# Relative-position attention: queries laid out per table product, table columns read from the resident rows

### What is the reference?

```python
def _L0_attn_ref(x, Wq, bq, Wk, bk, Wv, bv, Wo, bo, rel_emb):
    ...
    rel = rel_emb[idx]                       # idx = r - l + (L - 1)
    qk = jnp.einsum('bhld,bhrd->bhlr', q, k) / np.sqrt(HEAD_DIM)
    qk = qk + jnp.einsum('bhld,lrd->bhlr', q, rel)
    att = jax.nn.softmax(qk, axis=-1)
    out = jnp.einsum('bhlr,bhrd->bhld', att, v)
    ...
```

### What was edited?

The masked queries for the table products are stored in the order in which a product reads them: group of positions, head, position, so a product's 32 or 64 columns are one contiguous run of a partition. Before, they were 16 runs (one for each head) of two or four numbers, 64 bytes apart. The output columns in the bank keep their stride. VectorE's two laying operations and ScalarE's copy of the row of maxima now write with strides. The windows, their copies, their semaphores and the wait on them are gone; TensorE loads its weights from the resident rows `RS`, which get a row 96 of ones.

```diff
-        pool.memset(self.RS[:], 0.0).then_inc(self.cleared, 1)
+        pool.memset(self.RS[0:RK], 0.0).then_inc(self.cleared, 1)
+        pool.memset(self.RS[RK:RK + 1], 1.0)
...
-        win = s.sb("table_windows", [RK + 1, QT, 2, WIN + 2], F16)
-        qr = s.sb("step_q_rel", [RK + 1, QT, NH, LB], F16)
-        q4 = s.sb("step_q_rel4", [RK, QT, NH, LB], F16)
+        qr = s.sb("step_q_rel", [RK + 1, QT, LB // 2, NH, 2], F16)
+        q4 = s.sb("step_q_rel4", [RK, QT, LB // 4, NH, 4], F16)
...
-            def windows(engine, n, u):
-                x = (S + 2 + (AHEAD - 1) * LB) - LB * (n % STEPS)
-                engine.dma_start(win[0:RK, u, :, 0:WIN], RS[0:RK, :, x:x + WIN]).then_inc(win_loaded[u], 16)
...
-                        x = rt * P + LB - 2 - j
-                        last = nc.tensor.matmul(cols[:, :, j:j + together], win[0:rows, u, form, x:x + P],
-                                                moving[0:rows, u, :, j:j + together],
+                        x = S + AHEAD * LB - LB * (n % STEPS) + rt * P - j
+                        last = nc.tensor.matmul(cols[:, :, j:j + together], RS[0:rows, form, x:x + P],
+                                                moving[0:rows, u, j // together],
                                                 start=False, stop=(j == LB - together))
...
-                        pe.wait_ge(win_loaded[u], 16 * t + 16)
...
-                pe.wait_ge(ones_set, 1)
...
-                    nc.scalar.copy(qr[RK:RK + 1, u, :, :],
-                                   pt[RK:RK + 1, 0, :].rearrange("p (h l) -> p h l", l=LB)).then_inc(row_ready, 1)
+                    nc.scalar.copy(qr[RK:RK + 1, u].rearrange("p j h m -> p h j m"),
+                                   pt[RK:RK + 1, 0, :].rearrange("p (h j m) -> p h j m", h=NH, m=2)).then_inc(row_ready, 1)
...
-                windows(act, 0, 0)
                 load_keys(act, 0, (3, 4, 5, 0, 1, 2))
-                for n in range(1, AHEAD):
-                    windows(act, n, n)
...
-                            if rt == 2:
-                                windows(act, n + AHEAD, (q + AHEAD) % QT)
...
-                pool.memset(win[RK:RK + 1, :, 0, :], 1.0).then_inc(ones_set, 1)
...
-                        groups(dst), groups(q_in),
+                        dst.rearrange("p j h m -> p h j m"), groups(q_in),
...
-            RS = g.sb("RS", [RK, 2, RW], F16)
+            RS = g.sb("RS", [RK + 1, 2, RW], F16)
```

More of the change, by code:

```diff
@@ L965, in relative_attention @@
         mid = s.sb("mid", [P, 2, 8, D], F32)
-        win = s.sb("table_windows", [RK + 1, QT, 2, WIN + 2], F16)
-        qr = s.sb("step_q_rel", [RK + 1, QT, NH, LB], F16)
-        q4 = s.sb("step_q_rel4", [RK, QT, NH, LB], F16)
+        qr = s.sb("step_q_rel", [RK + 1, QT, LB // 2, NH, 2], F16)
+        q4 = s.sb("step_q_rel4", [RK, QT, LB // 4, NH, 4], F16)
         qk = s.sb("step_q_key", [RK, QT, NH, LB], F16)
         laid = s.sem("step_laid")
-        ones_set = s.sem("ones_row_set")
-        win_loaded = [s.sem(f"window_loaded{u}") for u in range(QT)]
         raw_ready = s.sem("raw_ready")
@@ L1018, in _ @@
                 sp.sem_inc(q_loaded, 96)
-                for u in range(QT):
-                    sp.wait_ge(win_loaded[u], 16 * (NB + (u < AHEAD)))
             @block.tensor
@@ L1028, in keys, with table @@
                                          qk[0:RK, u, 2 * g:2 * g + 2, :], start=(g == 0), stop=False)
-                def table(bank, u, rt, form, moving, rows, together):
+                def table(bank, n, u, rt, form, moving, rows, together):
                     cols = bank.rearrange("p (h l) -> p h l", l=LB)
                     for j in range(0, LB, together):
-                        x = rt * P + LB - 2 - j
-                        last = nc.tensor.matmul(cols[:, :, j:j + together], win[0:rows, u, form, x:x + P],
-                                                moving[0:rows, u, :, j:j + together],
+                        x = S + AHEAD * LB - LB * (n % STEPS) + rt * P - j
+                        last = nc.tensor.matmul(cols[:, :, j:j + together], RS[0:rows, form, x:x + P],
+                                                moving[0:rows, u, j // together],
                                                 start=False, stop=(j == LB - together))
@@ L1042, in raw @@
                         pe.wait_ge(laid, n + 1)
-                        pe.wait_ge(win_loaded[u], 16 * t + 16)
                     pe.wait_ge(raw_free, RT * n + rt + 1)
                     keys(pm[:, rt % 2, :], b, u, rt)
-                    table(pm[:, rt % 2, :], u, rt, 1, q4, RK, 4).then_inc(raw_ready, 1)
+                    table(pm[:, rt % 2, :], n, u, rt, 1, q4, RK, 4).then_inc(raw_ready, 1)
                 def score(n, u, rt, b):
@@ L1052, in score @@
                     keys(pz[:, rt % 2, :], b, u, rt)
-                    table(pz[:, rt % 2, :], u, rt, 0, qr, RK + 1, 2).then_inc(score_ready, 1)
+                    table(pz[:, rt % 2, :], n, u, rt, 0, qr, RK + 1, 2).then_inc(score_ready, 1)
                 def turn(n, u):
```

### What did one profiled run look like?

The page is one execution under the profiler, slowest core; times in us unless marked ns, Lnnn a source line. Parts: engine busy times, 40 slices in busy tenths (PEclk is TensorE's granted clock), DMA queues, the critical chain, the costliest instruction groups (busy, mean ns, idle before and its releaser), DMA issues. The chain is left out here.

```text
span 2195.6 us, 82585 instructions
## 1 busy us (share of the span) xinstructions
PE 1858.6 (85%) x34824; PEld 1526.0 (70%) x34824; DVE 1485.0 (68%) x2883; ACT 1210.3 (55%) x2137; POOL 1151.5 (52%) x1009
## 2 busy tenths in 40 slices
PE   4998759999999999999832686999999617999998
PEld 3555449999999999999732454777778514666665
DVE  5776647777677777776654895989997684444444
ACT  3223317777777777777533666888885441233222
POOL 1222128888778888877600244777773031444443
PEclk8999859999999999999966897999999855999999
DMA  3000382111111111111210142111110220000001
GB/s 111 0 0 1 107 117 53 44 49 49 41 43 46 52 45 48 41 35 34 76 54 12 39 92 83 58 38 57 57 39 1 80 81 1 1 0 0 0 0 39
DMA packets 109518, 94.68 MB, mean 43 GB/s; under 512 B 65048, under 2 KB 85192, under 8 KB 109240
## 3 DMA queue, kind: packets, MB, share of 16 engines
q1 hardware_dynamic: 94372, 61.72, 10.5%
q10 hardware_dynamic: 14868, 28.78, 5.0%
HBM read 47.95 MB, written 14.75 MB: 29 GB/s over the span
## 5 line engine op out<-in xcount | busy, mean ns | idle before, releaser
L1178 POOL TENSOR_TENSOR rel_probs<-rel_prob_full,rel_probs 128x512 f16<-128x512 f32 x512 | 622.5, 1242 | 183.0 <-ACT rel_prob_full L1160 139.8
L1217 DVE TENSOR_TENSOR rel_top<-rel_max_ps,rel_top 128x512 f16<-128x512 f32 x458 | 313.1, 684 | 183.8 <-PE rel_max_ps L1035 183.0
L1157 ACT ACTIVATE rel_probs<-rel_score_ps 128x512 f16<-128x512 f32 x448 | 267.6, 597 | 204.9 <-PE rel_score_ps L1035 183.0
L1035 PE MATMUL rel_score_ps<-rel_step_q_rel,rel_table_windows 97*128 97x32 f16 x8192 | 334.1, 193 | 3.1 <-issue 3.1
L1160 ACT ACTIVATE rel_prob_full<-rel_score_ps 128x512 f32<-128x512 f32 x512 | 303.2, 592 | 7.4 <-PE rel_score_ps L1035 0.7
L1961 POOL TENSOR_TENSOR heads_probs<-heads_prob_full,heads_probs 128x512 f16<-128x512 f32 (+3 forms) x256 | 248.5, 992 | 104.0 <-DVE heads_probs L1994 63.7
L1035 PEld LDWEIGHTS rel_score_ps<-rel_step_q_rel,rel_table_windows 97*128 97x128 f16 x8192 | 285.3, 100 | 3.8 <-issue 3.8
L2297 POOL TENSOR_TENSOR gelu_parts<-gelu_full,gelu_parts 128x512 f16<-128x512 f32 x128 | 148.1, 1157 | 232.7 <-DVE gelu_parts L2313 232.7
L1027 PE MATMUL rel_max_ps<-rel_step_q_key,KT 96*128 96x64 f16 x4192 | 213.3, 194 | 24.3 <-DMA KT<-key_parts 22.2
L1988 DVE TENSOR_TENSOR heads_biased<-heads_ps,heads_toeplitz 128x512 f32<-128x512 f32 (+3 forms) x384 | 197.8, 542 | 42.1 <-PE heads_ps L1880 40.9
L1035 PE MATMUL rel_max_ps<-rel_step_q_rel,rel_table_windows 96*128 96x64 f16 x4192 | 214.0, 194 | 5.5 <-issue 5.5
(11 more groups left out here) (346 smaller groups left out, 3484.0 us busy)
## 6 DMA issues: line engine op xcount, KB each, us to landing
rel_table_windows<-RS ACTq DMA_DIRECT2D x67, 395.2 KB, 3.7
unit_queries<-causal_QT SPq DMA_DIRECT2D x16, 512.0 KB, 4.2
heads_toeplitz<-bias_tables SPq DMA_DIRECT2D x16, 512.0 KB, 4.2
heads_q<-unit_queries SPq DMA_DIRECT2D x32, 256.0 KB, 4.4
Q<-query_parts SPq DMA_DIRECT2D x96, 64.0 KB
ln_out_weight_stage<-in_L_ffn_W SPq DMA_DIRECT2D x4, 1024.0 KB, 11.4
ln_ffn_weight_stage<-in_L_ffn_W SPq DMA_DIRECT2D x4, 1024.0 KB, 11.5
x_rows<-in_x SPq DMA_DIRECT2D x4, 512.0 KB, 5.5
```

Of the source, the lines that this page charges most:

```text
L1035: last = nc.tensor.matmul(cols[:, :, j:j + together], win[0:rows, u, form, x:x + P], moving[0:rows, u, :, j:j + together], start=False, st ...
L1157: nc.scalar.activation(probs[:, HI, rt, :, q * LB:(q + 1) * LB], pz[:, rt % 2, :].rearrange("p (h l) -> p h l", l=LB), ACT.Exp)
L1178: nc.gpsimd.tensor_tensor(probs[:, LO, rt, :, q * LB:(q + 1) * LB], full[:, rt % 4, :].rearrange("p (h l) -> p h l", l=LB), probs[:, HI, r ...
L1217: nc.vector.tensor_tensor(top[:, u % 2, :], pm[:, rt % 2, :], top[:, u % 2, :], ALU.max).then_inc(raw_free, 1)
```

### What were the times without the change?

| | |
|---|---|
| time, median of 3 | 2200.39 us (2199.74 to 2200.52) |
| profiled execution: its time, its span | 2197.27 us, 2195.6 us |
| relative attention's steps, first to last table product | 297.1 to 1082.9 us |
| TensorE (matmul) busy, 500 to 600 us | 98.50 us of 100, granted clock 1.00 |
| VectorE, ScalarE, GpSimd busy, 500 to 600 us | 71.82, 71.64 and 80.65 us of 100 |
| table products of the score (L1035) | 8192, mean 193 ns of one |
| table products of the rough maximum (L1035) | 4192 recorded, mean 194 ns of one |
| laying the queries for tables (L1204), two forms | 66 each, min 410 and 413 ns, median 776 and 775 ns |
| window copies (rel_table_windows<-RS) | 67, 395.2 KB each, 3.7 us from issue to landing |
| copying the row of maxima (L1138) | 65, median 578 ns |
| DMA share and traffic, 500 to 600 us | 0.17, 45 GB/s |

### What was predicted before the run?

The prediction took TensorE, busy 98.50 of 100 us, to bound the stage. Its terms, 12 us from the pace plus 3 from the start minus 4 for VectorE, gave 11 us less, 2189 us, range 2164 to 2207 us.

### Faster or slower?

New time over old: 0.989, so faster.

The kernel after takes 2177.64 us (median of 4, 2175.91 to 2178.54), 22.8 us less than the 2200.45 us of the kernel before beside it. The ratio is 0.989, with a 95% interval from 0.9872 to 0.9907. The profiled execution took 2175.91 us, its span is 2174.2 us against 2195.6 us. The relative attention, from its first key products to its last group of 32-column products, went from 785.7 us (296.70 to 1082.41) to 766.3 us (295.40 to 1061.65); that is 19.4 of the 21.4 us by which the spans differ.

What follows compares the result with a forecast made beforehand.

Steps and rivals of the forecast that it cites:

- The pace of the 32-column products: TensorE's 8192 table products on 32 columns: 4.7 ns above the value products, 38 us; a third, about 12 us, goes.
- What the queues and the start give, 3 us: Stage start: the first key products' 22.23 us wait for the keys shortens by 3 us without the window copies.
- What VectorE takes back, 4 us: TensorE's fifth key tile waits for laid queries, and strided writes may lengthen VectorE's laying: 4 us lost for both.
- The way to the other side: VectorE's two layings lengthen 0.2 us each, wait grows 0.4 us in 48 steps, pace stays: 2216 us; slower had 0.21.

### Why was the prediction wrong?

The prediction gave 2189 us and 11 us less, with 0.52 for faster. The kernel became faster, inside its range of 2164 to 2207 us, but by 22.8 us, twice as much.

**The pace of the 32-column products.** They were 4.7 ns above the value products, 38 us in all, and the prediction expected a third of that to go, 12 us, since the rows couldn't tell strided reading from strided writing. This term was mis-sized and is the step that failed. Strided reading was the whole of it: a group of 16 went from 488 to 407 ns, 30.5 to 25.4 ns for one, 41 us of TensorE's time, while the writes into the bank kept their stride. With the layout alone and the windows kept, 16 products take 0.41 us; with the copies gone and the old layout, they stay at 0.48 us.

In the two profiled executions this pace is also the main cause of the outcome: the relative attention (the stage) became 19.4 us shorter, and 13.5 us of that show in the medians of its steps. Net of the stalls for which TensorE's rows name no releaser it took 775.7 us before, 760.1 us with the layout alone, 774.7 us with the copies gone alone and 759.0 us after. The timed runs are less clear. On another chip the layout alone took 0.9935 of the time before (0.9909 to 0.9962) and the copies' going alone 0.9899 (0.9836 to 0.9961). The kernel after was not run there, and which half weighs more in the time stays open.

The Trainium skill, page "SBUF — State Buffer", section "Door 1: The DMA port swizzle", says that SBUF has 16-byte lines, that two consecutive accesses to the same line are enough for full bandwidth, and that an access that crosses to a new line pays a penalty. If two accesses are enough, runs of two half-width numbers are free, and the traces disagree: they cost 5.1 ns on 32 columns. With the penalty the traces agree in direction, since every second number of such a product begins a new line. Runs of four on 64 columns cost at most 1 ns.

**What the queues and the start give, 3 us.** The first key products started at 295.40 instead of 296.70 us, 1.3 us less. Their wait for the keys, 22.23 us, did not shrink by the 3 us that the three copies stood for, of which one alone was issued ahead of the keys; it became a wait of 21.60 us for the first laid queries, whose transfers land no earlier (VectorE starts on them at 293.86 us, at 293.10 us before). Answering to the earlier trace rows, TensorE's timeline after:

```profile
295.40 0.58 PE L1019 MATMUL rel_max_ps<-rel_step_q_key,KT 96*128 96x64 f16 x8 [21.60 <-DVE rel_step_q_rel L1188]
```

The copies have another price that the prediction didn't count, having put all but the first ones off the path: with them gone alone, the kernel took 1.0% less, as above, on a chip where the kernel before had 2204.72 us at least. Its trace shows 1.0 us of this in the pace of the stage and 4.5 us in stalls without a releaser, 5.5 against 10.0 us; the rest stays open.

**What VectorE takes back, 4 us.** The prediction named a place where it shows, the fifth key tile's wait for the laid queries, and said that a faster first half of the step is partly eaten by it. The size was wrong, 4 us for about 27: TensorE's 41 us came out as 13.5 us. The reason was not the one it named either. Writing the laid queries flat left the steps without value products at 10.17 and 10.16 us, and laying them a step earlier took the wait away and left the span at 2175.2 us, against 2174.2 us. What held these steps is GpSimd, which needs 9.86 us for its eight operations and 0.36 us for VectorE's cast between them, 10.22 us in all, and which needed 10.17 us before. With half of GpSimd's work left out these steps fell to 9.46 and 9.56 us and the kernel took 2165.78 us; with two of VectorE's laying operations left out GpSimd's eight took 9.44 us, the steps 9.80 us, and the kernel 2165.77 us. Either one brought the stage from 766.3 to below 750 us. In the profile before this could be read from GpSimd's rows in such a step, which had no idle time but those 0.36 us; its mean load of 80% over all steps hid it.

The steps with value products took part of it too. The interval with the first three value groups gave 0.63 us, all of TensorE's own saving of 0.64 us. The one with the other five gave 0.04 us. There TensorE waits 0.32 us for VectorE's running maximum and 0.26 us for its reduction. In VectorE's order both stand behind the takes, the layings and the normalising of the tile, in an interval whose key tiles TensorE has delayed by 3.2 us of value products. With half of GpSimd's work left out both waits are gone, and with two layings left out the first is; the shortest of these intervals then took 13.72 and 13.78 us, against 14.32 us. So VectorE, slowed by GpSimd, holds this interval, as far as two experiments made for the other steps can show it.

**The way to the other side** was that strided writing lengthens the laying by 0.2 us each, for 2216 us, which lay outside the range given. The operation that lays pairs did lengthen, from 776 to 952 ns, the one that lays runs of four did not, 775 to 742 ns; the steps didn't follow, since GpSimd set them.

### What carries over to other kernels?

When one engine is busy for 98 of 100 us, lay out one period of the loop and add up every other engine in it, with the waits that can't be hidden; a second engine at the same period caps what the first can give back, and a mean over unlike steps hides it. Here a third of TensorE's 41 us came out, most of it in the one interval of four in which neither GpSimd nor VectorE was short. A wait names who came last, not who is short: taking away the wait for the laid queries moved nothing, while halving another engine's work gave 16.9 us of the stage. And a matmul on few columns that runs slower than another on as many is worth a look at how its moving operand lies, before its output.

### What did the runs show of the hardware?

Sixteen runs of two half-width numbers, 64 bytes apart, made a 32-column product start 30.5 ns after the one before; one contiguous run made it 25.4 ns, about that of the 33-column value products, 25.3 ns. At 64 columns runs of four and one contiguous run differ by 1 ns at most, 29 to 30 ns each. The output of the 32-column products still goes into the bank in pairs 128 bytes apart, at no visible price. The Trainium skill, page "PSUM — Partial Sum Buffer", section "Specifications (TRN2)", says that any non-contiguous pattern there slows matmuls significantly; for these pairs of two full-width numbers the traces disagree, though no run here made that output contiguous.

VectorE's and GpSimd's operations lengthen each other. The laying of the key queries, whose code is the same everywhere, took 678 ns on average with half of GpSimd's work and 1036 ns with all of it, the cast 417 and 881 ns; GpSimd's operation took 1255 ns, and 1197 ns with two of VectorE's left out. The Trainium skill, page "SBUF — State Buffer", section "SBUF: two separate sides", says that the two share a pair of ports as an exclusive lock, held for a whole instruction. The trace agrees. In the kernel after, the laying of the key queries starts at 759.19 us, while a GpSimd operation runs until 759.81 us; it ends at 760.36 us, 0.55 us after that operation. GpSimd's next operation, from 759.77 us, takes 1.61 us, where the one before took 1.17 us. The takes of the running maximum, which read one input from a bank, keep to 0.67 to 0.69 us beside the same GpSimd operations.

A laying operation that writes pairs 64 bytes apart takes 574 ns at its shortest and 410 ns when it writes flat; one that writes runs of four takes 402 ns, against 413 ns flat.
